# A four-stage image kernel: softplus as one function, loops written out, sums regrouped

**Profile.** One profiled execution on the slowest core, in us unless ns is written; L12 is line 12 of the kernel. 1 busy time (PEld: TensorE's weight loads), 2 busy tenths in 40 slices (PEclk: granted clock), 3 DMA queues, 4 the chain that ended last, 5 costly groups with the idle time before them and its releaser, 6 DMA issues. The chain is left out here.

```text
span 20350.2 us, 184019 instructions
## 1 busy us (share of the span) xinstructions
PE 13599.4 (67%) x47074; PEld 4943.0 (24%) x47074; DVE 18393.4 (90%) x11898; ACT 11461.6 (56%) x12716; POOL 17198.0 (85%) x7352
## 2 busy tenths in 40 slices
PE   4885666666666666666666666666666668888885
PEld 2331111111111111111111111111111134444444
DVE  5778999999999999999999999999999978888896
ACT  1115666666666666666566666666666646666663
POOL 3777888888888988888888888888888968888881
PEclk8887777777777777777777777777777789999997
DMA  3224555555545555555555455554555511011113
GB/s 120 94 91 121 134 127 126 129 130 134 128 126 128 131 133 129 126 128 132 131 131 127 127 131 131 131 127 127 130 132 130 128 41 31 25 31 31 31 27 137
DMA packets 615483, 2240.63 MB, mean 110 GB/s; under 512 B 74881, under 2 KB 92147, under 8 KB 591091
## 3 DMA queue, kind: packets, MB, share of 16 engines
q1 hardware_dynamic: 610146, 2232.63, 42.2%
q10 hardware_dynamic: 5265, 7.14, 0.1%
HBM read 990.77 MB, written 174.96 MB: 57 GB/s over the span
## 5 line engine op out<-in xcount | busy, mean ns | idle before, releaser
L1359 POOL TENSOR_TENSOR h<-h,c_bc 128x1024 f32<-128x1024 f32 x4096 | 9620.9, 2359 | 1534.0 <-DVE h L1311 1494.3
L1311 DVE TENSOR_TENSOR_SCAN h<-da,state,px 128x1024 f32<-128x1024 f32 x3328 | 7810.9, 2347 | 559.2 <-PE py L1016 168.6
L1176 ACT ACTIVATE da<-d_bc,a_neg 128x1024 f32<-128x1024 f32 x3328 | 3796.6, 1145 | 3500.2 <-DVE h L1311 3476.0
L1002 PE MATMUL px<-cf,bsel 32*128 32x512 f32 x4096 | 2023.6, 1083 | 3854.4 <-DVE h L1311 3854.4
L1305 DVE TENSOR_TENSOR px<-px,du_bc 128x1024 f32<-128x1024 f32 x3328 | 4099.1, 1232 | 287.8 <-PE px L1002 70.5
L1948 POOL TENSOR_TENSOR acc<-acc,ta 128x1024 f32<-128x1024 f32 (+1 forms) x1040 | 2424.8, 2339 | 492.5 <-DVE acc L1848 366.9
L1016 PE MATMUL py<-h,ysel 128*32 128x512 f32 x16384 | 2393.2, 710 | 96.8 <-POOL h L1359 96.1
L1848 DVE SCALAR_TENSOR_TENSOR p_c<-zb,w_dw,p_c 128x1024 f32<-128x1024 f32 (+1 forms) x1560 | 1987.0, 1274 | 43.7 <-PE p_c L1620 11.2
L1351 POOL TENSOR_TENSOR xs<-du_bc,b_bc 128x1024 f32<-128x1024 f32 x768 | 1807.7, 2354 | 0.0
L1311 DVE TENSOR_TENSOR_SCAN h<-px,state,xs 128x1024 f32<-128x1024 f32 x768 | 1743.1, 2326 | 0.0
L1002 PEld LDWEIGHTS px<-cf,bsel 32*128 32x128 f32 x4096 | 488.7, 290 | 4993.7 <-DVE h L1311 4635.0
(11 more groups left out here) (222 smaller groups left out, 20126.8 us busy)
## 6 DMA issues: line engine op xcount, KB each, us to landing
d_bc<-delta SPq DMA_DIRECT2D x1024, 512.0 KB, 8.3
du_bc<-du SPq DMA_DIRECT2D x1024, 512.0 KB, 8.2
c_bc<-c_rows_dram SPq DMA_DIRECT2D x1024, 512.0 KB, 4.5
b_bc<-c_rows_dram SPq DMA_DIRECT2D x256, 512.0 KB, 7.9
hx<-x_dram SPq DMA_DIRECT2D x252, 256.5 KB, 5.3
st_x<-in_x_dram SPq DMA_DIRECT2D x32, 1024.0 KB, 4.8
ax<-in_x_dram SPq DMA_DIRECT2D x64, 512.0 KB, 3.4
xr<-x_dram SPq DMA_DIRECT2D x64, 512.0 KB, 5.8
```

The lines of the kernel that those rows point to most:

```text
L1002: last = nc.tensor.matmul(px[(t.par + q + q // 2) % 2][:, cut], bsel[rows, q, :], cf[rows, cut], start=True, stop=True)
L1176: nc.scalar.activation(out[:, :], d_bc[:, n % J, :], ACT.Exp, scale=a_neg[t.l][:, n:n + 1]).then_inc(da_done, 1)
L1311: nc.vector.tensor_tensor_scan(h[:, n % 8, PAD:T + PAD], a[:, :], x[:, :], state[:, 2 * t.l + t.b, n:n + 1], ALU.mult, ALU.add).then_inc(s ...
L1359: nc.gpsimd.tensor_tensor(out=h[:, n % 8, 0:T], in0=h[:, n % 8, PAD:T + PAD], in1=c_bc[q % 2][:, :], op=ALU.mult).then_inc(m2_done, 1)
```

**Timings so far.**

| what | value |
| --- | --- |
| time, median of 3 | 20360.88 us (20354.01 to 20361.54) |
| the profiled execution's own time | 20351.94 us |
| its span | 20350.2 us |
| VectorE busy | 18393.4 us (90%) |
| Pool busy | 17198.0 us (85%) |
| PE busy | 13599.4 us (67%) |
| ScalarE busy | 11461.6 us (56%) |
| mean granted clock of TensorE | 0.777 |
| the addition of softplus on Pool, one | 2.35 us |
| delta*u on Pool, one | 2.36 us |
| Abs, Relu, Exp, Ln, one of each | 1.11, 1.10, 1.05, 1.15 us |

**Task.**

```
delta = softplus(u @ W_dt + b_dt)
for each state n of 16:
    h[n, t] = exp(delta[t] * A[n]) * h[n, t-1] + delta[t] * u[t] * B[n, t]
y[t] = sum over n of h[n, t] * C[n, t] + D * u[t]
```

**Change tried.** Softplus becomes one function of ScalarE, followed by a load of the tables for the next functions. Pool's addition is gone, and delta*u is made after state 6 rather than 7. All hardware loops become straight code. In the attention the sigmoid is written into PSUM in place, Pool makes six sums instead of five, and PE adds three partial sums instead of four. In the Fourier stage PE widens ahead of the projection within a tick.

```diff
@@ scan, ScalarE
             def front_soft(t):
-                front_abs(t)
-                front_exp(t)
-                front_ln(t)
-
-            def front_abs(t):
                 act.wait_ge(proj_ps, t.nth(1, 2))
                 if t.from_(1):
                     act.wait_ge(du_done, t.nth() - 1)
-                nc.scalar.activation(sp[:, :], pm[:, :], ACT.Abs, bias=dt_b[t.l]).then_inc(soft, 1)
-                nc.scalar.activation(delta[:, :], pm[:, :], ACT.Relu, bias=dt_b[t.l]).then_inc(soft, 1)
-
-            def front_exp(t):
-                act.wait_ge(soft, t.nth(0, 4))
-                nc.scalar.activation(sp[:, :], sp[:, :], ACT.Exp, scale=-1.0).then_inc(soft, 1)
-
-            def front_ln(t):
-                act.wait_ge(soft, t.nth(2, 4))
-                nc.scalar.activation(sp[:, :], sp[:, :], ACT.Ln, bias=one_c[:, :]).then_inc(soft, 1)
+                nc.scalar.activation(delta[:, :], pm[:, :], ACT.Softplus, bias=dt_b[t.l]).then_inc(dl_done, 1)
+                act.preload_act_table_set("natural_log_exp_and_others")
...
                 if after:
-                    front_abs(after)
+                    front_soft(after)
                 decay(t, 12)
-                if after:
-                    front_exp(after)
-                if after:
-                    front_ln(after)
                 decay(t, 8)
@@ scan, PE
             def back_z(t, now, after):
                 pe.wait_ge(yg_done, t.nth())
                 if after:
-                    pe.wait_ge(soft, after.nth(1, 4))
+                    pe.wait_ge(dl_done, after.nth())
@@ scan, Pool
-            def front_dl(t):
-                pool.wait_ge(soft, t.nth(3, 4))
-                nc.gpsimd.tensor_tensor(out=delta[:, :], in0=delta[:, :], in1=sp[:, :], op=ALU.add).then_inc(dl_done, 1)
...
-                    if after and n == DL_AT:
-                        front_dl(after)
                     if after and n == DU_AT:
                         front_du(after)
...
-        OUT_AT, DL_AT, DU_AT, ZN_AT = 0, 6, 7, 13
+        OUT_AT, DU_AT, ZN_AT = 0, 6, 13
@@ scan, all engines
-            with eng.Fori(2, NK - 1) as k:
-                tasks = turn_tasks(k, k, -2)
-                run(tasks, Task(k, -3, 1, 1, k - 2), Task(k, 2, 0, 0, k + 1), {1: k - 2})
...
+            around = [None, *TASKS, None]
+            for i, t in enumerate(TASKS):
+                k = t.c // 4 - 1 if t.c % 4 == 3 and t.c >= 7 else None
+                main(t, around[i], around[i + 2], k)
@@ attention
-        PAIRS = [(0, 1), (2, 3), (4, 5), (6, 7), (6, 8)]
-        SUMMED = {0: 1, 2: 2, 4: 3, 6: 5}
+        PAIRS = [(0, 1), (2, 3), (0, 2), (4, 5), (6, 7), (6, 8)]
+        SUMMED = {0: 3, 4: 4, 6: 6}
...
-                    if k >= 6:
-                        add(s, 2 * (k - 6))
+                    if k == 7:
+                        add(s, 0)
+                    if k == 8:
+                        add(s, 4)
...
-                    if s.from_(2):
-                        act.wait_ge(g_done, s.nth(0, 1) - 2)
-                    nc.scalar.activation(sig[s.par][:, :], p_s[:, :], ACT.Sigmoid, bias=s_bias[:, :]).then_inc(sig_done, 1)
+                    nc.scalar.activation(p_s[:, :], p_s[:, :], ACT.Sigmoid, bias=s_bias[:, :]).then_inc(sig_done, 1)
@@ Fourier, PE
+                    if not no_next and j in WIDEN_AT:
+                        widen(ns, r + b, nb, WIDEN_AT[j])
                     if not first and j in PROJECT_AT:
                         project(s - 1, nb, r if rows_left else None, PROJECT_AT.index(j))
                     if not no_next:
-                        if j in WIDEN_AT:
-                            widen(ns, r + b, nb, WIDEN_AT[j])
```

More of the change, by code:

```diff
@@ L36, in _ @@
                 eng.dma_start(xt[i][:, :], src[:, i * T:(i + 1) * T]).then_inc(x_in[i], 16)
-            with eng.Fori(1, NK // 2) as k:
+            for k in range(1, NK // 2):
                 for i in range(2):
@@ L43, in _ @@
         def _(eng):
-            with eng.Fori(0, NK // 2) as k:
+            for k in range(0, NK // 2):
                 for i in range(2):
@@ L394, in attention_layer @@
         xr = [sb(f"axr{i}", [128, T]) for i in range(2)]
-        sig = [sb(f"sig{i}", [128, T]) for i in range(2)]
         g = [sb(f"g{i}", [128, GW]) for i in range(2)]
@@ L424, in attention_layer, with __init__ @@
         block = ctx.enter_context(nc.Block())
-        PAIRS = [(0, 1), (2, 3), (4, 5), (6, 7), (6, 8)]
-        SUMMED = {0: 1, 2: 2, 4: 3, 6: 5}
+        PAIRS = [(0, 1), (2, 3), (0, 2), (4, 5), (6, 7), (6, 8)]
+        SUMMED = {0: 3, 4: 4, 6: 6}
+        NP, NA = len(PAIRS), len(SUMMED)
         class Step:
-            def __init__(self, m, c):
-                self.m, self.c = m, c
+            def __init__(self, c):
+                self.c = c
                 self.par = c % 2
-                self.pair = m + c // 2
-                self.last = isinstance(m, int) and c == NK
+                self.pair = c // 2
+                self.last = c == NK
             def from_(self, i):
-                return not isinstance(self.m, int) or self.c >= i
+                return self.c >= i
             def nth(self, n, per_step):
-                return self.m * (2 * per_step) + (self.c * per_step + n + 1)
+                return self.c * per_step + n + 1
             def at(self, per_step, offset=0):
-                return self.m * (2 * per_step) + (self.c * per_step + offset)
+                return self.c * per_step + offset
             def other(self, d):
-                return Step(self.m, self.c + d)
+                return Step(self.c + d)
         def run(step):
             def whole(eng):
[L456 to L462, removed]
+                for c in range(NK + 1):
+                    step(Step(c))
             return whole
@@ L505, in step @@
                 load_residual(s)
-            load(Step(0, 0))
+            load(Step(0))
             run(step)(eng)
-            store(Step(0, NK - 1))
-            store(Step(0, NK))
+            store(Step(NK - 1))
+            store(Step(NK))
             eng.wait_ge(x_out[0], 16 * (NK // 2 + 1))
@@ L587, in step @@
                     prepare(s.other(1))
-            load_maps(Step(0, 0))
-            prepare(Step(0, 0))
+            load_maps(Step(0))
+            prepare(Step(0))
             run(step)(act)
@@ L654, in step @@
                     dve.wait_ge(f_ps, s.nth(k, NKS))
-                    if s.from_(1) and k % 2 == 0 and k < 8:
-                        dve.wait_ge(acc_done, s.nth(k // 2, 4) - 4)
+                    if s.from_(1) and k in SUMMED:
+                        dve.wait_ge(acc_done, s.nth(list(SUMMED).index(k), NA) - NA)
                     nc.vector.tensor_tensor(out=pr[k][:, :], in0=g[s.par][:, at:at + T], in1=p_f[(s.par + k) % 2][:, :],
@@ L664, in step @@
                         make_g(s.other(1))
-            make_g(Step(0, 0))
+            make_g(Step(0))
             run(step)(dve)
-            output(Step(0, NK))
-            statistics(Step(0, NK))
+            output(Step(NK))
+            statistics(Step(NK))
         @block.gpsimd
@@ L803, in mamba_layer, with __init__, turn_tasks, whole_run @@
         class Task:
-            def __init__(self, turn, c, l, b, k):
-                self.turn, self.c, self.l, self.b, self.k = turn, c, l, b, k
+            def __init__(self, c, l, b, k):
+                self.c, self.l, self.b, self.k = c, l, b, k
                 self.par = c % 2
             def nth(self, n=0, per_task=1):
-                return self.turn * (J * per_task) + (self.c * per_task + n + 1)
+                return self.c * per_task + n + 1
             def from_(self, q):
[L812 to L828, removed]
-            with eng.Fori(2, NK - 1) as k:
-                tasks = turn_tasks(k, k, -2)
-                run(tasks, Task(k, -3, 1, 1, k - 2), Task(k, 2, 0, 0, k + 1), {1: k - 2})
-            run(end + final, Task(0, 4 * (NK - 1) - 3, 1, 1, NK - 3), None, {1: NK - 3, 5: NK - 2})
+                return self.c >= q
+        def turn_tasks(k):
+            at = 4 * k - 2
+            return [Task(at, 0, 0, k), Task(at + 1, 1, 0, k - 1), Task(at + 2, 0, 1, k), Task(at + 3, 1, 1, k - 1)]
+        TASKS = [Task(0, 0, 0, 0), Task(1, 0, 1, 0)]
+        for k in range(1, NK):
+            TASKS += turn_tasks(k)
+        TASKS += [Task(4 * NK - 2, 1, 0, NK - 1), Task(4 * NK - 1, 1, 1, NK - 1)]
+        def whole_run(main):
+            around = [None, *TASKS, None]
+            for i, t in enumerate(TASKS):
+                k = t.c // 4 - 1 if t.c % 4 == 3 and t.c >= 7 else None
+                main(t, around[i], around[i + 2], k)
         def da_of(t, n):
@@ L837, in chunk_before @@
         def chunk_before(t):
-            return Task(t.turn, t.c + 1, 1, t.b, t.k - 1)
-        FIRST, LAST = Task(0, 0, 0, 0, 0), Task(0, 4 * NK - 1, 1, 1, NK - 1)
+            return Task(t.c + 1, 1, t.b, t.k - 1)
+        FIRST, LAST = TASKS[0], TASKS[-1]
         N_W = 2 * 8 + 3
```

(48 more changed lines are left out.)

66 lines of the change are left out of this document (30 added, 36 removed).

**Forecast.** The scan stage sets most of the time and VectorE bounds it. Gains of 330 (scan) + 60 (attention) + 130 (Fourier) + 20 (rest) = 540 us take 20361 to about 19820 us, range 19640 to 20060.

**After the run.** The edit saved 2.2% of the run time.

The changed kernel takes 19905.61 us (median of 4, 19896.09 to 19908.49) against 20361.21 us of the kernel before beside it (20354.01 to 20364.47). The ratio is 0.9776, with a 95% interval of 0.9759 to 0.9793: 455 us faster. Its profiled execution took 19903.3 us, with a span of 19901.5 us.

A forecast was written before the change was run, and what follows sets the result against it.

The forecast's parts named there:

- Softplus is worth nothing, as VectorE bounds the scan and Pool waits for it: Scan stage: functions taken off ScalarE and the addition off Pool lie off the path; softplus was given no gain.
- The loops give the scan 330 us: Scan stage: straight code saves 1.2 to 1.4 us on some 246 looped tasks, 300 to 345 us, say 330.
- In the attention what remains is the loop, 60 us: Attention: Pool comes close to filling the step, so only the loop gains, 1 us on 65 steps, 60 us.
- In the Fourier stage widening first and straight code take 130 us: Fourier stage: widening ahead of projection and straight code take 2 us off 64 slots of VectorE's p_fr wait, 130 us.
- The last stage and the statistics, 20 us: Last stage and statistics: together they were to give 20 us.
- The rival, fetching of the written-out code, 20,750 us: Scan: code transfers sharing DMA engines with broadcasts hold each task 1.5 us beyond savings, about 20,750 us; slower at 0.04.

**Why the prediction was right and where it missed.**

The prediction was 19820 us with a range of 19640 to 20060 us and faster at 0.93; measured were 19905.61 us. The direction held and the time lies in the range, 86 us above the time predicted. That it came so near is in part luck: two of the terms were too large and one was met by a cause that the prediction did not see. By steps:

**The main cause.** 242 of the 449 us that the span lost are in the scan, and 233 of them are the place of one register instruction ahead of a scan. In the hardware loop VectorE's wait for its own product stood on a register instruction that made the value of the next wait, and the scan came behind it: 1.36 us from product to scan, where straight code has 1.27 us. With that wait moved behind the others in the looped kernel and nothing else, the time fell from 20362.61 to 20132.37 us; with all loops written out and nothing else it fell to 20130.03 us. The scan stage was 14652.8 and 14651.5 us in these two, against 14885.6 us before. That the loop itself costs, by its branches or by fetching, is excluded for this stage, to the 13 us by which stages vary. The Trainium skill, "Perfetto Trace Analysis", section Per-engine timelines, has a sequencer-only instruction hold its sequencer through its wait, where an engine instruction waits in a queue and lets the next be decoded. The trace agrees: the register instruction began 0.04 us behind the product's end and the scan 0.09 us later still, and with the wait moved the scan began 0.09 us sooner after its product.

**Softplus is worth nothing, as VectorE bounds the scan and Pool waits for it.** This held. With softplus alone put back the time was 19914.89 us, 9 us more, and VectorE's wait for the sums py 155.4 us against 153.7 us. The prediction put that wait down to PE's own order, which softplus leaves alone, and that fits: it was 0.75 us in the task shown and is 0.76 us after.

**The loops give the scan 330 us.** The mechanism was right (the gaps between product and scan) and the size was off: 242 us in all, 234 of them by the loops. The term was 1.2 to 1.4 us per task on some 246 tasks, from four straight tasks of 56.6 us and one looped of 57.81 us. These two differ by 1.2 us, which is 295 us; 1.4, and so the 330 us taken, has no row behind it. Nor were the rows typical: over all tasks the mean was 57.68 us before and is 56.76 us after, 0.92 us less. The four straight tasks lie ahead of the first statistics of VectorE, which take 1.26 us in every fourth task later on. A sum over the widened gaps would have been nearer: moving the wait took 261 us off them, 1.07 us for each of the 244 looped tasks, and longer waits for PE took 31 us of it back.

**In the attention what remains is the loop, 60 us.** This was wrong. The stage fell by 93 us, but with the loops alone written out it took 1154 us and not 1137. The sigmoid's move from a tile in SBUF into PSUM did it, 116 us with the old sums and 44 us with the new. The regrouped sums brought nothing on top of it: put back alone they gave 1038 us against 1044. Without it they would have brought 66 us (1154 to 1088 us). While VectorE made g, the gated input of the next step, from two tiles in SBUF, the addition of Pool beside it took 3.33 us and not 2.36, and that addition leads to the next p_f, the map in PSUM that VectorE's next product reads; no such addition is left in the changed kernel, where the longest takes 2.370 us. The Trainium skill, "SBUF — State Buffer", section SBUF: two separate sides, has VectorE with two SBUF inputs and GpSimd share a port pair that the one that starts first holds for a whole instruction. The rows agree: the longer addition begins 0.16 us into g (1.28 us) and takes 0.97 us more, most of the 1.12 us that g still runs. This is about half of the 116 us: steps in which TensorE was granted 2.4 GHz throughout went from 16.35 to 15.56 us, 51 us over 64 steps. The other 65 us lie in the steps in which TensorE's granted clock fell from 2.4 to 1.2 GHz: 42 of the 64 with the tile and 26 without, 276 and 92 us at the lower level; four matmuls that took 1.98 us at the one level took 3.78 us at the other. The prediction passed this edit over and gave it no term. That other places of the product tiles, or the changed waits of PE and ScalarE, play a part was not tried.

**In the Fourier stage widening first and straight code take 130 us.** The first half is right, the second wrong. The order alone, in the looped kernel, takes the stage from 3518 to 3423 us; the loops alone leave it at 3521 us. The term was 2 us per slot and measured 1.5 us (96 us over 64 slots).

**The last stage and the statistics, 20 us.** What lies outside the three stages gave 18 us (809 to 791 us). With the loops alone written out it was 799 us, so 10 us of them are the loops; where the rest comes from stays open.

**The rival, fetching of the written-out code, 20,750 us.** It did not come. The queues that bring in the code moved 6.16 and 3.43 MB in place of 0.54 and 0.32 MB, 0.1% of the DMA engines each, and the delta broadcasts land in 8.5 us where they took 8.3.

The sum missed by 88 us in the scan and 34 us in the Fourier stage, and got back 33 us in the attention through a cause that it did not see. The attention is 17 us longer with straight code and nothing else, little more than untouched stages vary; 42 of its steps in place of 39 had the lower clock in them. Open is what decides in which steps the clock falls: the mean granted clock between 500 and 1400 us is 0.88 with straight code alone against 0.89 before, and it is 0.96 with the old sums and the sigmoid in PSUM, where PE is busy 772 us of the 900 and not 750.

**What to carry to other kernels.**

Before a loop is written out, read the compiled order of the bounding engine: in the looped scan the wait that ends last had to stand last, directly ahead of the instruction that needs it, as a wait further up fell on a register instruction. Here moving one wait was worth as much as writing out every loop. A tile that VectorE reads beside a second one in SBUF can be charged to Pool, one stage of sums away; look for instructions of one group whose longest is far above the median. Try edits to one stage in pairs as well as alone: here the new sums were worth 66 us without the other edit and nothing with it. Credit a change by its parts: softplus, named first in it, moved 9 us of 455.

**What the runs showed that was not expected.**

- The loops of this kernel cost only in the scan, where a register instruction stood behind an ending wait: 233 us with the wait moved and 234 us with the loops written out. In the attention a register instruction stands behind the wait for p_f as well (it begins at 1212.41 us and the product at 1212.49 us), and straight code gained nothing there.
- In the attention a step with TensorE's clock at 1.2 GHz in it took on average 2.6 us more than one without (18.92 against 16.35 us, with straight code alone), and moving the sigmoid into PSUM also cut the time at 1.2 GHz from 276 to 92 us.
- Two instructions on different engines slowed each other: an addition of Pool 3.33 to 3.35 us in place of 2.36, g on VectorE 1.51 us in place of 1.28, and neither with the second operand of g in PSUM.
